# A vision tower layer: first norm in five row tiles instead of six, values by way of memory

**Trace summary.** The page is one execution under the profiler, slowest core; times in us unless marked ns, Lnnn a source line. Parts: engine busy times, 40 slices in busy tenths (PEclk is TensorE's granted clock), DMA queues, the critical chain, the costliest instruction groups (busy, mean ns, idle before and its releaser), DMA issues.

```text
span 149.4 us, 3505 instructions
## 1 busy us (share of the span) xinstructions
PE 143.4 (96%) x1392; PEld 126.7 (85%) x1392; DVE 67.2 (45%) x207; ACT 60.5 (41%) x163; POOL 36.1 (24%) x54
## 2 busy tenths in 40 slices
PE   6989999999999999999999999999999999999991
PEld 4757767667789788799999999999998999999970
DVE  1054889999999488950412011110255210202152
ACT  0313258686876635326541705234134053250040
POOL 8224405676374977080000000000000000000000
PEclk9999999999999999999999999999999999999999
DMA  5999918011621999000510956839360000000005
GB/s 137 351 389 384 372 44 291 7 26 36 218 102 41 309 384 399 24 0 4 197 83 13 342 211 215 347 70 421 92 263 0 4 0 0 2 0 4 0 19 148
DMA packets 7328, 22.23 MB, mean 149 GB/s; under 512 B 1184, under 2 KB 4624, under 8 KB 5264
## 3 DMA queue, kind: packets, MB, share of 16 engines
q1 hardware_dynamic: 6192, 20.66, 38.6%
q10 hardware_dynamic: 1120, 1.35, 2.7%
HBM read 20.76 MB, written 0.62 MB: 143 GB/s over the span
## 4 chain that ended last, share of the span: by engine, by line
PE 82%; DVE 7%; DMA 5%; SPq 2%; issue 2%; ACT 1%; DVEq 0%
PE psum L1026 82%; DMA xps<-xp_dram 5%; DVE hb L1005 2%; DVE xn L661 1%; SPq L237 1%; DVE pr L684 1%; DVE mx L677 0%; DVE stat L637 0%; DVE sc L744 0%; DVE rstd L655 0%; ACT lex L489 0%; DVE zr L755 0%; DVE nt L649 0%; SPq L245 0%; SPq L238 0%
## 5 line engine op out<-in xcount | busy, mean ns | idle before, releaser
L596 ACT ACTIVATE km<-psum,b1s 128x160 f32<-128x160 f32 x64 | 25.2, 394 | 42.3 <-PE psum L1026 36.8
L1026 PE MATMUL psum<-tokT,w1s 128*128 128x160 f32 (+2 forms) x264 | 38.4, 298 | 0.0
L1026 PEld LDWEIGHTS psum<-tokT,w1s 128*128 128x128 f32 x264 | 36.2, 190 | 0.1
L1026 PE MATMUL psum<-km,w2s 128*128 128x160 f32 x256 | 35.9, 299 | 0.0
L1026 PEld LDWEIGHTS psum<-km,w2s 128*128 128x128 f32 x256 | 35.2, 190 | 0.2 <-issue 0.2
L992 DVE TENSOR_SCALAR xps<-psum,b2s 128x120 f32<-128x120 f32 x16 | 5.5, 343 | 50.5 <-PE psum L1026 50.5
L1026 PE MATMUL psum<-front,xps 128*114 128x256 f32 (+1 forms) x60 | 15.8, 387 | 0.6 <-DMA xps<-xp_dram 0.6
L1026 PEld LDWEIGHTS psum<-front,xps 128*114 128x114 f32 (+1 forms) x60 | 8.9, 165 | 3.7 <-DMA xps<-xp_dram 1.4
L335 POOL TENSOR_TENSOR pr<-pr,wrec 128x608 f32<-128x608 f32 x8 | 9.7, 1208 | 8.5 <-DVE wrec L698 8.4
L434 ACT ACTIVATE xnT<-psum 128x228 f32<-128x228 f32 (+1 forms) x12 | 4.0, 335 | 9.2 <-PE psum L1026 9.1
L447 ACT ACTIVATE km<-psum,const 128x228 f32<-128x228 f32 (+1 forms) x20 | 7.2, 420 | 0.5 <-PE psum L1026 0.5
(11 more groups left out here) (106 smaller groups left out, 179.2 us busy)
## 6 DMA issues: line engine op xcount, KB each, us to landing
w1s<-w_dram SPq DMA_DIRECT2D x8, 1024.0 KB, 7.5
w2s<-w_dram SPq DMA_DIRECT2D x8, 1024.0 KB, 4.9
xps<-xp_dram SPq DMA_DIRECT2D x3, 342.0 KB, 7.1
vz<-xv SPq DMA_DIRECT2D x32, 19.0 KB
front<-fr_dram SPq DMA_DIRECT2D x3, 185.0 KB, 3.6
front<-fr_dram ACTq DMA_DIRECT2D x3, 185.0 KB, 3.8
xps<-xp_dram SPq DMA_DIRECT2D x2, 228.0 KB, 8.0
out_dram<-hb SPq DMA_DIRECT2D x4, 112.0 KB, 2.0
```

Of the source, the lines that this page charges most:

```text
L596: nc.scalar.activation(gT[:, e % 2, c, :], bank[F1_BANK[i % 4]][:, 0:SLOTS], ACT.Gelu, bias=b1s[:, e * NH + c:e * NH + c + 1]).then_inc(ge ...
L1026: return nc.tensor.matmul(out_, lhsT, rhs, start=start, stop=stop, **kw)
```

**Timings so far.**

| what | value |
|---|---|
| time, median of 3 (lowest, highest) | 151.40 us (151.27, 152.07) |
| the profiled execution: its own time, and the span of its profile | 151.44 us, 149.4 us |
| busy over the span: TensorE, VectorE, ScalarE, GpSimd | 143.4, 67.2, 60.5, 36.1 us |
| 20 to 28 us: TensorE, VectorE, ScalarE, GpSimd busy | 8.00, 7.59, 4.72, 3.37 of 8 us |
| 28 to 36 us | 7.71, 7.53, 6.63, 5.58 of 8 us |
| 36 to 44 us | 7.86, 7.73, 6.31, 4.36 of 8 us |
| granted TensorE clock, mean | 0.999 |
| waits of TensorE before 60 us: first constants, patch rows' DMA, normalised rows, router columns | 1.2, 0.6, 0.3, 0.3 us |
| issue of the `vz` DMAs on the queue of SyncE | 12.4 to 21.5, 30.1 to 37.6, 38.1 to 47.2 us |

**Computes.**

```python
x = jnp.einsum('bnf,df->bnd', x, W_lin) + b_lin          # 16 x 36 patches of 768 values
h = concatenate([class_token, x], axis=1) + position_embeddings
h = concatenate([cls_tok, h], axis=1)                    # (16, 38, 256)
...
q, k, v = (einsum('bthc,oc->btho', xh, W) for W in (Wq, Wk, Wv))     # 16 heads of 16
attn = softmax(where(j > i, -inf, einsum('bihc,bjhc->bhij', q, k)))
h = h + einsum('bhij,bjhc->bihc', attn, v).reshape(b, t, d) @ Wu.T + bu   # of _layernorm(h)
...
scores = softmax(einsum('bsd,ed->bse', x, router_w))     # x = _layernorm(h)
gate_vals, sel_idx = top_k(swapaxes(scores, 1, 2), 10)
y = gelu(tokens @ w1 + b1) @ w2 + b2                     # 8 experts, 256 -> 1024 -> 256
h = h + scatter_add(y * gate_vals)
```

**Patch.** The first norm goes in five tiles in place of six groups. Tiles 0 to 3 have 128 rows: the 114 tokens of three pictures and the first 14 tokens of one of the last four pictures. Tile 4 has the other 24 tokens of each of these four, 96 rows. The patches come from memory in this order. Tile 4 takes its constant addends as a seventh product with a one-hot matrix. The reordered rows go to a scratch tensor in memory, in token order, and `vz` is filled from there with two DMAs per tile. ScalarE lays the transposed rows back into token order in `xnT`, so keys, scores and everything behind work on the old groups; tiles 0 to 3 take two copies for that. The residual rows of the last four pictures are gathered by eight small DMAs into `hx`. The lists of GpSimd and SyncE change their order, and TensorE gets nine products of the identity with itself, which nothing reads.

```diff
 
+
+TILES, TILE = 5, 128
+EXTRA = TILE - GT
+REST = S - EXTRA
+SPLIT = B - (TILES - 1)
+
+def tile_rows(t):
+    return TILE if t < TILES - 1 else (TILES - 1) * REST
+
+def tile_tokens(t):
+    if t < TILES - 1:
+        return [*range(GT * t, GT * t + GT), *range((SPLIT + t) * S, (SPLIT + t) * S + EXTRA)]
+    return [(SPLIT + j) * S + EXTRA + i for j in range(TILES - 1) for i in range(REST)]
+
+def tiles_of(g):
+    return g + 1 if g < TILES - 1 else TILES
+
+def norm_rows(g, norm):
+    return rows(g) if norm else tile_rows(g)
...
             sp.dma_start(wus[:], wu).then_inc(in_wu, 16)
             patch_rows(4)
-            patch_rows(5)
+            sp.dma_start(posf[:, TILE + D:], pos[:, TILE + D:]).then_inc(in_pos_last, 16)
             sp.dma_start(rws[:], rw).then_inc(in_rw, 16)
             sp.dma_start(b1s[:], b1).then_inc(in_b, 16)
             sp.dma_start(b2s[:], b2).then_inc(in_b, 16)
 
-            def values(g):
-                if g == 0:
+            def rows_out(t):
+                sp.wait_ge(xv_done, t + 1)
+                if t < TILES - 1:
+                    sp.dma_start(scratch[GT * t:GT * t + GT, :], xv[0:GT, t, :]).then_inc(in_rows_out[t], 16)
+                    r = (SPLIT + t) * S
+                    sp.dma_start(scratch[r:r + EXTRA, :], xv[GT:TILE, t, :]).then_inc(in_rows_out[t], 16)
+                else:
+                    r = SPLIT * S
+                    sp.dma_start(scratch[r:TOK, :].rearrange("(j s) d -> j s d", s=S)[:, EXTRA:S, :],
+                                 xv[0:tile_rows(t), t, :]).then_inc(in_rows_out[t], 16)
+            def values(t):
+                if t == 0:
                     sp.wait_ge(vz_ready, 1)
-                sp.wait_ge(xv_done, g + 1)
+                if t < TILES - 1:
+                    sp.wait_ge(in_rows_out[t], 32)
+                    b, n = GB * t, GB
+                else:
+                    sp.wait_ge(in_rows_out[t], 16)
+                    b, n = SPLIT, TILES - 1
                 for f in range(2):
-                    for b in range(pics(g)):
-                        sp.dma_start(vz[S * f:S * f + S, FIRST[g] + b, f, :],
-                                     xv[S * b:S * b + S, g, 128 * f:128 * f + 128]).then_inc(in_v[g], 16)
+                    sp.dma_start(vz[S * f:S * f + S, b:b + n, f, :],
+                                 scratch[S * b:S * (b + n), 128 * f:128 * f + 128].rearrange(
+                                     "(b s) d -> s b d", s=S)).then_inc(in_v[t], 16)
+            def first_residuals(j):
+                sp.wait_ge(hb_done, j + 1)
+                r = S * (j % 2)
+                sp.dma_start(hx[r:r + EXTRA, j // 2, :], hb[GT:TILE, j, :]).then_inc(in_hx[j // 2], 16)
+            def last_residuals(j):
+                sp.wait_ge(hb_done, TILES)
+                r = S * (j % 2) + EXTRA
+                sp.dma_start(hx[r:r + REST, j // 2, :], hb[REST * j:REST * j + REST, TILES - 1, :]).then_inc(
+                    in_hx[j // 2], 16)
 
             def weights1(e):
                 if e >= NBUF:
...
                     sp.wait_ge(f2_ps, 2 * (e - NBUF + 1))
                 sp.dma_start(w2s[:, e % NBUF, :, :], w2[e, :, :, :]).then_inc(in_w2[e % NBUF], 16)
 
+            rows_out(0)
             weights1(0)
             weights2(0)
             values(0)
+            rows_out(1)
             values(1)
+            rows_out(2)
+            values(2)
             weights1(1)
-            values(2)
+            rows_out(3)
+            first_residuals(0)
             values(3)
+            first_residuals(1)
+            first_residuals(2)
+            rows_out(4)
+            first_residuals(3)
             weights2(1)
             values(4)
-            values(5)
+            for j in range(TILES - 1):
+                last_residuals(j)
             for e in range(2, E):
                 weights1(e)
                 weights2(e)
...
             value_rows(1)
             half_variance(2, 0)
             centring()
+            value_rows(2)
+            residual(1)
             half_variance(3, 0)
             divide_weights(0)
-            residual(1)
+            value_rows(3)
             divide_weights(1)
             residual(2)
             half_variance(4, 0)
-            value_rows(2)
             divide_weights(2)
-            value_rows(3)
             residual(3)
-            half_variance(5, 0)
-            divide_weights(3)
             value_rows(4)
             residual(4)
+            divide_weights(3)
             divide_weights(4)
-            residual(5)
             half_variance(0, 1)
             divide_weights(5)
             half_variance(1, 1)
-            value_rows(5)
             divide_weights(6)
             divide_weights(7)
             half_variance(2, 1)
...
                 act.wait_ge(ln_done[norm], g + 1)
                 if norm == 1:
-                    act.wait_ge(rstd_done[0], g + 1)
+                    act.wait_ge(rstd_done[0], tiles_of(g))
                 nc.scalar.activation(r0[0:n, g:g + 1], lnv[0:n, g:g + 1], ACT.Exp, scale=-0.5).then_inc(r0_done[norm], 1)
+            def take_tile(t):
+                n, g0 = tile_rows(t), SPLIT * S
+                act.wait_ge(xnt_ps[0], t + 1)
+                turned = bank[T_BANK[0][t]][:, 0:2 * n].rearrange("p (c t) -> p c t", c=2)
+                if t < TILES - 1:
+                    nc.scalar.activation(xnT[:, :, g0 + S * t:g0 + S * t + EXTRA], turned[:, :, GT:TILE], ACT.Copy)
+                    nc.scalar.activation(xnT[:, :, GT * t:GT * t + GT], turned[:, :, 0:GT], ACT.Copy).then_inc(
+                        xnt_done[0], 1)
...
             def add_rows(g, norm):
-                n = rows(g)
-                if norm == 0 and g == 0:
-                    dve.wait_ge(patch_done, 1)
-                    nc.vector.tensor_copy(h[0:n, 0, :], bank[PATCH_BANK[0]][0:n, 0:D]).then_inc(h_done[0], 1)
+                n = norm_rows(g, norm)
+                if norm == 0 and g in (0, TILES - 1):
+                    dve.wait_ge(patch_done, g + 1)
+                    nc.vector.tensor_copy(h[0:n, g, :], bank[PATCH_BANK[g]][0:n, 0:D]).then_inc(h_done[0], 1)
                 elif norm == 0:
                     dve.wait_ge(patch_done, g + 1)
                     dve.wait_ge(rows_ready, 1)
@@ -627,36 +708,41 @@
                                             ALU.add).then_inc(h_done[0], 1)
                 else:
                     dve.wait_ge(o_ps, g + 1)
-                    dve.wait_ge(hb_done, g + 1)
-                    nc.vector.tensor_tensor(h[0:n, g, :], bank[O_BANK[g]][0:n, 0:D], hb[0:n, g, :],
+                    if g < TILES - 1:
+                        dve.wait_ge(hb_done, g + 1)
+                        rest = hb[0:n, g, :]
+                    else:
+                        dve.wait_ge(in_hx[g - TILES + 1], 64)
+                        rest = hx[0:n, g - TILES + 1, :]
...
             newton_square(4, 0)
             weight_factors(2)
             subtract_max(3)
-            add_rows(5, 0)
             newton_apply(4, 0)
-            row_stats(5, 0)
             normalise(4)
-            mean_var(5, 0)
             weight_sums(3)
             row_max(4)
-            newton_square(5, 0)
             weight_factors(3)
             subtract_max(4)
-            newton_apply(5, 0)
             add_rows(0, 1)
-            normalise(5)
             row_stats(0, 1)
             row_max(5)
             weight_sums(4)
...
+                n = tile_rows(g)
                 if ks[0] == 0:
                     pe.wait_ge(in_xp[g], 16)
-                a = KF * (row0(g) - GT)
+                a = KF * TILE * (g - 1)
                 x = xps[:, a:a + KF * n].rearrange("p (k t) -> p k t", k=KF)
                 for k in ks:
-                    last = mm(bank[PATCH_BANK[g]][0:n, 0:D], x[:, k, :], wls[:, k, :], k == 0, k == KF - 1)
+                    last = mm(bank[PATCH_BANK[g]][0:n, 0:D], x[:, k, :], wls[:, k, :], k == 0,
+                              k == KF - 1 and g < TILES - 1)
+                if g == TILES - 1 and ks[-1] == KF - 1:
+                    pe.wait_ge(in_pos_last, 16)
+                    last = mm(bank[PATCH_BANK[g]][0:n, 0:D], posf[:, TILE + D:TILE + D + n], posf[:, TILE:TILE + D],
+                              False, True)
                 if ks[-1] == KF - 1:
                     last.then_inc(patch_done, 1)
 
             def transpose_rows(g, norm):
-                n = rows(g)
+                n = norm_rows(g, norm)
                 pe.wait_ge(xn_done[0] if norm == 0 else h_done[1], g + 1)
                 if norm == 0 and g == 0:
                     pe.wait_ge(in_const, 16)
...
@@ -1285,43 +1370,40 @@
             patches(4, range(2, 3))
             pe.wait_ge(km_act, 4)
             transpose_rows(2, 0)
-            pe.wait_ge(h_done[0], 4)
-            patches(5, range(0, 1))
             fold_values()
             pe.wait_ge(xnt_done[0], 3)
             project_k(2)
+            patches(4, range(3, 4))
```

(111 more changed lines are left out.)

9 lines of the change are left out of this document (4 added, 5 removed).

**Forecast.** TensorE was taken as almost full, VectorE nearly so. 0.5 us less TensorE load, 0.5 less waiting, up to 0.35 more at the start and some tenths of ScalarE copies: likeliest 0.5 us less, 150.9 us, range 150.1 to 151.9.

**After the run.** Slower: a run takes 5.2% more time than it did.

The changed kernel takes 160.18 us (median of four executions, 158.79 to 162.87) against 151.38 us (151.27 to 152.07): ratio 1.052, 95% interval 1.045 to 1.059. Ratios leave out executions that are over 1.5% above the fastest of the same kernel, here the one at 162.87 us, so they are not the quotients of the medians. The profiled execution took 159.36 us, its span is 157.6 us, 8.2 us more than before.

The account below looks back on a forecast made before the run.

Parts of the forecast that it names:

- the one on the values: SyncE's queue: values' trip through memory takes two transfers in sequence, issued in fewer, ending in time; no cost given.
- the strongest way to the slower side: Values or first residual rows late behind a megabyte of weights; TensorE waits once about 2 us, 152.9 us; slower 0.17.
- The term for a later start: Front and first two patch transfers grow by about 135 KB, up to 0.35 us more at the start.
- The term for VectorE: The sixth tile's six instructions on VectorE go, about 2.3 us less work.
- The 0.5 us less waiting of TensorE: VectorE's gain removes TensorE's waits near 32 and 38 us, 0.4 to 0.8 us, summed as 0.5.
- TensorE's own load: Sixth tile's products and transposes go, one addend and nine identity products come; load falls some 0.5 us.
- five tiles shorten the path by about half a microsecond: First norm in five tiles, not six: likeliest 0.5 us less for the whole kernel, 150.9 us.
- everything from the router on stays as it is: The stages from the router to the kernel's end: no change.

**Why the prediction was wrong.**

The forecast was 150.9 us, 0.5 us faster, with a range up to 151.9 us; measured were 160.18 us against 151.38 us, ratio 1.052.

The step that failed is the one on the values: that the new trip through memory "takes two transfers in sequence, but is issued in fewer and ends in time too". It did not end in time. The forecast gave no time for the trip and put its cost at nothing. The main cause of the outcome is that the attention could use the values of the last tile only 4.2 us later (at 49.16 us before, at 53.33 us after), and that TensorE, idle for 3.5 us of it, then worked at half its clock, for another 4.1 us (6.59 us of work became 10.67 us). Shown twice, by changes to the transfers alone: with the stores and reads only cut into row counts that spread over the DMA engines, the kernel took 152.11 us against 151.78 us, ratio 1.001; with only two megabytes of weights moved behind the values, 151.79 us, ratio 0.999, though two of those ten executions took 157.5 and 157.6 us at a mean clock of 0.95. And with TensorE kept busy in both waits while the values stayed late, by 5.2 us in this kernel, it took 156.16 us against 151.51 us, ratio 1.029, with a full clock and 6.59 us for the work behind: about half of the loss is lateness, the rest the clock.

Why the values were late has two parts, and taking away either is enough. First, the reads have 38 rows and the stores 114, and such transfers kept few DMA engines busy: a share of 0.14 of the sixteen, at 41 GB/s, from 24 to 31 us, though the queue waited for a store in most of it. With no weights near, the last reads took 5.9 us for 152 KB; and a tile's store took 4.7 us behind such reads, 1.4 us when the reads were cut to 32 and 6 rows and the stores to 112 and 2. How much of this is the reads and how much the stores no run separates. The Trainium skill, DMA: Bandwidth & Descriptors, section "Why a DMA increments its semaphore by 16 and not by 1", says that a DMA of this kind runs on the largest number up to 16 that divides the outermost counts of both sides, so 2 engines for 38 rows and 6 for 114. The trace agrees, as far as a mean share can: two of sixteen is 0.125, and 0.14 was measured. Second, weights stood ahead of the values in the same queue: with the rows cut, the fourth tile's store took 5.4 us behind a megabyte of weights and 1.4 us with the weights moved away as well. The kernel before had 38 rows in its 32 small copies too; but they went straight from the normalised rows, and no later issue in the queue waited for one of them to land. That this is why they were in time there is argued, not tested.

The forecast had named this as the strongest way to the slower side, with the right place and one of the two parts of the mechanism: residual rows or values behind a megabyte of weights, TensorE waiting once. The few DMA engines were not in it, and its size was wrong. It gave 2 us and 152.9 us, where TensorE waited 0.3 and 3.5 us and was 4.2 us late, and it left the clock out, which doubled the loss. What it left uncounted is the chain: five times a store and its reads, the reads waiting for the store to land and the next store standing behind them, had to fit into the 36 us from 13 to 49 us, beside four megabytes of weights and on few DMA engines.

The term for a later start, from the larger patch transfers, was up to 0.35 us and measured 0.76 us in the changed kernel, 0.58 us with the rows cut and the weights moved behind (first product of the third tile at 11.32 us for 10.74). It was under-sized: it took 375 GB/s, where from 2 to 8 us 333 GB/s were moved, and the rest of the difference stays open.

The term for VectorE, 2.3 us less work, was mis-sized: VectorE's busy time from 20 to 44 us went from 22.85 to 21.73 us, 1.1 us less, in the kernel with the rows cut and the weights behind. The 0.5 us less waiting of TensorE that was to follow from it did not come: in the same stretch TensorE was idle for 0.43 us before and for 0.34 us in that kernel. TensorE's own load, forecast to fall by 0.5 us, did not fall: busy 23.57 us before and 23.66 us in that kernel, into which the later start also shifts some of the patch products. That five tiles shorten the path by about half a microsecond fits the lines, though it wasn't tested alone: after a start 0.6 us later the eighth pair's scores start where they did, within 0.02 us. But this is all, and the start eats it: the change with the rows cut and the weights behind takes 151.69 us, ratio 0.999 (0.997 to 1.001). Taking the nine identity products out as well moved nothing in the four of twelve executions that kept their clock (ratio 0.9996), as they stand in waits for ScalarE and VectorE; in the other eight the mean clock was 0.965 to 0.986 and the time 153.65 to 157.19 us. That everything from the router on stays as it is held: the changed kernel is 8.2 us late there, and 8.2 us at its end.

**What to carry to other kernels.**

When a transfer's rows are given by the problem (38 tokens, 114 rows), cut off the part that divides by 16 and send the rest by itself; fewer and larger transfers can still be slower as a chain if they keep two or so of sixteen engines busy (152 KB in 5.9 us here). When one engine's list waits for a transfer to land before it issues the next, count the whole chain of trips against the time of first use, with what stands before each in the queue. And price a wait of TensorE twice: by its length, and by the half clock that can follow it (4.1 us here behind a wait of 3.5 us).

**What the runs showed of the hardware.**

- A wait of TensorE of 1.03 us at 44.3 us was followed by half clock in one execution; 0.33 us at the same place in another was not. Products of the identity in the wait kept the clock at 1.00. The Trainium skill, TensorE: Matmul & The Clock Gate, Part 1, says that the throttled state is the default and activity releases it, which fits both.
- Without nine products of about 0.25 us each, in a stretch where TensorE then idles 2.2 us in five pieces, eight of twelve executions of a program were 1.6 to 4% longer than the best, at a lower mean clock; with them, none of ten. That the idle pieces are what lowered it is likely, not shown, as no such execution is profiled.
- Reads of 38 rows, 152 KB in all, took 5.9 us with no weights beside them, at a DMA share of 0.18 and 51 GB/s from 44.6 to 48.0 us.
- A store to memory of 128 rows of 1 KB, in row counts that divide by 16 but for two small rests, was followed by its reads 1.4 us after its last part was issued, when no weights and no reads over few engines stood before it.
